# Building the transposed adjacency from groups of 25 destinations in a GNN and MoE kernel

## The diff under test

Destinations are cut into 25 groups of G = 25. A matrix product with a triangle of ones ranks, for each group, the chunks that touch it, and the first U = 5 of them are chosen by two more products, which bring source and destination columns of the chosen chunks. For each group VectorE makes two one-hots of 125 x 5 x 125 (source within its block; source block and destination within the group), and five matmuls give 25 columns of the transposed adjacency for all five source blocks. Addresses are fixed. If a group touches over five chunks, a loop does further rounds. The normalised h0 is written by ScalarE instead of VectorE. SyncE's wait for the last block of A is gone, since the buffers of the weights lie on nothing of this stage any more. The addition of x and h0 comes behind the last diagonal.

```diff
@@ sync
             for i in range(2):
                 sp.dma_start(w1[i][:], w1_of[i]).then_inc(s_w1[i], 16)
-            sp.wait_ge(s_adj, T)
             for i in range(2):
                 sp.dma_start(w2[i][:], w2_of[i]).then_inc(s_w2[i], 16)
...
@@ scalar
-            a_copy(0)
-            for b in range(1, T):
-                a_copy(b)
-                at_copy(b - 1)
...
+            block_copy(0)
+            act.wait_ge(s_var, 1)
+            sc.activation(vroot[0:P, :], veps[0:P, :], ACT.Sqrt).then_inc(s_root, 1)
+            act.wait_ge(s_nrm, 1)
+            for t in range(T):
+                sc.activation(h0[:, t, :], x_sb[:, t, :], ACT.Identity, bias=negm[:, t:t + 1],
+                              scale=rstd[0:P, t:t + 1]).then_inc(s_h0, 1)
+            act.wait_ge(s_pre, PRE)
+            block_copy(1)
+            for b in range(2, T):
+                agg_copy(b - 2)
+                block_copy(b)
             agg_copy(T - 2)
             agg_copy(T - 1)
@@ vector
+            dve.wait_ge(s_rank, 1)
             dve.wait_ge(s_cst, 7)
...
+            link(v.scalar_tensor_tensor(rank[:], touch[:], -FAR, ps[0:C, 6, 0:NG], ALU.mult, ALU.add))
+            choose(0).then_inc(s_sel, 1)
+
+            def columns():
+                v.tensor_copy(col_s[:], ps[0:P, 6, 128:128 + NV])
+                return v.tensor_tensor(col_m[:], ps[0:P, 6, 256:256 + NV], grp_of[:], ALU.subtract)
+
+            def group_onehots(g, slot):
+                c = slice(g * U, (g + 1) * U)
+                for one, iota, col in ((one_s, iota_s, col_s), (one_m, iota_m, col_m)):
+                    last = v.tensor_tensor(one[slot][:], iota[:].unsqueeze(1).broadcast_to([P, U, P]),
+                                           col[:, c].unsqueeze(2).broadcast_to([P, U, P]), ALU.is_equal)
+                last.then_inc(s_sm, 1)
+
+            def block_onehots(b, first=0, end=GB):
+                for g in range(b * GB + first, b * GB + end):
+                    if g >= NSM:
+                        dve.wait_ge(s_vis, g - NSM + 1)
+                    group_onehots(g, g % NSM)
...
-            windows(0)
-            more_sources(0)
-            more_sources(1)
-            windows(1)
-            more_sources(2)
-            windows(2)
+            block_onehots(0)
...
             dve.wait_ge(s_x, 16)
-            layernorm(h0, x_sb, 1, s_h0)
+            layernorm(None, x_sb, 1, None)
+            v.scalar_tensor_tensor(negm[:], mv[0:P, :, 0], -1.0, rstd[0:P, :], ALU.mult, ALU.mult).then_inc(s_nrm, 1)
...
             dve.wait_ge(s_pre, PRE)
             v.memset(hT[:, :, N:NP], 0.0).then_inc(s_hpad, 1)
-            for b in range(2, T):
-                if b >= 3:
-                    more_sources(b)
-                    windows(b)
-                at_diag(b - 2)
...
+            for b in range(1, T):
+                block_onehots(b, 0, 2)
+                at_diag(b - 1)
+                block_onehots(b, 2, GB)
             at_diag(T - 1)
+            dve.wait_ge(s_round, 1)
+            more_rounds = dve.value_load(rounds_i[0:1, 0:1], min_val=0, max_val=XROUNDS)
+            with dve.If(more_rounds > 0):
...
+            v.tensor_tensor(x_sb[:], x_sb[:], h0[:], ALU.add).then_inc(s_acc0, 1)
@@ tensor
+            t_.matmul(ps[0:C, 6, 0:NG], before[0:C, 0:C], touch[:], start=True, stop=True)
+            t_.matmul(ps[:, 6, 64:64 + NG], ones_b[0:C, :], touch[:], start=True, stop=True).then_inc(s_rank, 1)
+
+            def chosen_columns(code):
+                for at, of in ((128, src_s), (256, code_m)):
+                    last = t_.matmul(ps[0:P, 6, at:at + NV], of[:], sel[:].rearrange("c g u -> c (g u)"),
+                                     start=True, stop=True)
+                last.then_inc(s_col, 1)
+
+            def visit(g, slot, q):
+                at = ps[0:P, q + g % GB // 4, g % GB % 4 * P:(g % GB % 4 + 1) * P]
+                for u in range(U):
+                    last = t_.matmul(at, one_s[slot][:, u, :], one_m[slot][:, u, :], start=(u == 0), stop=(u == U - 1))
+                last.then_inc(s_vis, 1)
...
+            visits(0)
+            visits(1)
+            pe.wait_ge(s_round, 1)
+            more_rounds = pe.value_load(rounds_i[0:1, 0:1], min_val=0, max_val=XROUNDS)
+            for b in range(2, T):
+                block_aggregate(b - 2)
+                visits(b)
+            block_aggregate(T - 2)
+            block_aggregate(T - 1)
+            with pe.If(more_rounds > 0):
...
```

More of the change, by code:

```diff
@@ L36, in gnn_moe_kernel @@
     KH = H // 128
-    U = 11
-    CP = -(-C // U) * U
+    G = 25
+    NG = N // G
+    GB = P // G
+    U = 5
+    NV = NG * U
+    NSM = 8
+    XROUNDS = -(-C // U) - 1
     HALF = 313
@@ L92, in gnn_moe_kernel @@
         rH0 = Region(T * D * 4)
-        rAT = Region(T * N * 4)
+        rAT = Region(12500)
         rHT = Region(T * D * 4)
         rRaw = Region(2 * 8192)
-        rWin = Region(CP * P * 2)
-        rOh = Region(CP * N * 2)
+        rWin = Region(22000)
+        rOh = Region(110000)
         m = rMisc.place
         ident = m("ident", [128, 128], f32)
-        iota16 = m("iota16", [128, N], i16)
         vrows = m("vrows", [3 * (KH + KD), 128], f32)
@@ L105, in gnn_moe_kernel @@
         ones_b = m("ones_b", [P, 128], bf16)
-        zero_b = m("zero_b", [P, P], bf16)
         before = m("before", [P, P], bf16)
@@ L111, in gnn_moe_kernel @@
         pidx = m("pidx", [128, 1], f32)
[L112 to L115, removed]
         cmin = m("cmin", [C, 1], f32)
         cmax = m("cmax", [C, 1], f32)
[L118 to L127, removed]
+        grp_lo = m("grp_lo", [C, NG], f32)
+        grp_hi = m("grp_hi", [C, NG], f32)
+        touchf = m("touchf", [C, NG], f32)
+        touch = m("touch", [C, NG], bf16)
+        rank = m("rank", [C, NG], f32)
+        iota_u = m("iota_u", [C, U], f32)
+        grp_of = m("grp_of", [P, NV], f32)
+        iota_s = m("iota_s", [P, P], i16)
+        iota_m = m("iota_m", [P, P], i16)
+        steps = m("steps", [1, XROUNDS], f32)
+        more = m("more", [1, XROUNDS], f32)
+        most = m("most", [1, 2], f32)
+        rounds_i = m("rounds_i", [1, 1], i32)
+        negm = m("negm", [P, T], f32)
         st6 = m("st6", [128, T, 6], f32)
@@ L155, in gnn_moe_kernel @@
         aT = [rAT.place(f"aT{i}", [P, T, P], f32) for i in range(2)]
-        ablk = rAT.place("ablk", [P, N], f32)
         rAT.rewind()
@@ L184, in gnn_moe_kernel @@
         w1 = [rRaw.place(f"w1_{i}", [128, KD, 512], f32) for i in range(2)]
-        win = rWin.place("win", [P, CP, P], bf16)
+        one_s = [rWin.place(f"one_s{i}", [P, U, P], bf16) for i in range(NSM)]
+        one_m = [rWin.place(f"one_m{i}", [P, U, P], bf16) for i in range(NSM)]
         rWin.rewind()
@@ L207, in gnn_moe_kernel @@
         ring += w1 + w2 + [ring_x]
+        src_s = rRt.place("src_s", [C, P], f32)
+        src_t = rRt.place("src_t", [C, P], f32)
+        code_m = rRt.place("code_m", [C, P], f32)
+        sel = rRt.place("sel", [C, NG, U], f32)
+        col_s = rRt.place("col_s", [P, NV], f32)
+        col_m = rRt.place("col_m", [P, NV], f32)
+        assert rRt.at - rRt.start <= 5120
+        rRt.rewind()
         onehot = [rOh.place("onehot0", [P, T, 2, 128], bf16), rRt.place("onehot1", [P, T, 2, 128], bf16)]
@@ L242, in gnn_moe_kernel @@
         s_a = sem("scalar_step")
[L243 to L247, removed]
+        s_edgef, s_touch, s_rank, s_code, s_sel, s_col, s_round = (sem(n) for n in (
+            "edges_float", "groups_touched", "chunk_ranks", "edge_codes", "chunk_choice", "chosen_columns", "rounds"))
+        s_vecT, s_sm, s_vis, s_atc, s_at, s_h0, s_nrm, s_xs = (sem(n) for n in (
+            "vectors_T", "group_onehots", "group_visited", "aT_copied", "aT_ready", "h0_ready", "norm_ready", "extra_round"))
         s_agg, s_hT, s_hpad = (sem(n) for n in ("aggregated", "hT_ready", "hT_padded"))
@@ L260, in gnn_moe_kernel @@
         s_lv = sem("extra_step")
-        s_acc = sem("base_sum")
+        s_acc, s_acc0 = sem("base_sum"), sem("first_sum")
         s_sg, s_su, s_sd = sem("shared_gate"), sem("shared_up"), sem("shared_down")
@@ L374, in _ @@
             g = nc.gpsimd
-            g.iota(iota16[:], pattern=[[1, N]], base=0, channel_multiplier=0).then_inc(s_cst, 1)
+            imp = dict(allow_small_or_imprecise_dtypes=True)
+            g.iota(grp_lo[:], pattern=[[G, NG]], base=0, channel_multiplier=0, **imp).then_inc(s_cst, 1)
+            g.iota(grp_hi[:], pattern=[[G, NG]], base=G, channel_multiplier=0, **imp).then_inc(s_cst, 1)
+            g.memset(before[:], 1.0).then_inc(s_cst, 1)
+            pool.wait_ge(s_cst, 3)
+            g.affine_select(out=before[:], in_=before[:], compare_op=ALU.is_gt, fill=0.0, base=0,
+                            pattern=[[1, P]], channel_multiplier=-1).then_inc(s_cst, 1)
+            g.memset(ones_b[:], 1.0).then_inc(s_cst, 1)
+            g.iota(iota_u[:], pattern=[[1, U]], base=-int(FAR), channel_multiplier=0, **imp).then_inc(s_cst, 1)
```

(260 more changed lines are left out.)

2 lines of the change are left out of this document (removed).

## The computation

```
h0  = layernorm(x)
agg = segment_sum(h0[src], dst)            # equals A @ h0, A[d, s] = number of edges s -> d
h   = (1 + eps) * h0 + agg
h   = relu(batch_norm(h @ W1 + b1))        # 512 -> 1024
h   = relu(batch_norm(h @ W2 + b2))        # 1024 -> 512
x   = x + h0 + h
y   = layernorm(x)
out = x + shared experts (2) + 64 routed experts, top 6 of each row, on y
```

## Where the time went without the edit

| | |
|---|---|
| median of 3 runs | 833.97 us (833.4 to 834.65) |
| profiled execution | 833.87 us, span 832.1 us |
| TensorE busy | 758.2 us (91%) |
| VectorE busy | 287.0 us (34%) |
| ScalarE busy | 197.1 us (24%) |
| DMA rate in the first six slices of 20.8 us, GB/s | 223, 103, 1, 1, 209, 412 |

### One profiled run, no edit

One profiled execution on the slowest core, in us unless ns is written; L12 is line 12 of the kernel. 1 busy time (PEld: TensorE's weight loads), 2 busy tenths in 40 slices (PEclk: granted clock), 3 DMA queues, 4 the chain that ended last, 5 costly groups with the idle time before them and its releaser, 6 DMA issues. The chain is left out here.

```text
span 832.1 us, 18524 instructions
## 1 busy us (share of the span) xinstructions
PE 758.2 (91%) x7234; PEld 498.7 (60%) x7234; DVE 287.0 (34%) x904; ACT 197.1 (24%) x502; POOL 174.2 (21%) x154
## 2 busy tenths in 40 slices
PE   0799999998899999999999999999999999999920
PEld 0467777756566666666666665555666666565510
DVE  7776035268733344322221222222212222221003
ACT  0021124123133333333322222212222222222200
POOL 5000000001122333222231322323213223232210
PEclk9999999999999999999999999999999999999975
DMA  7300592123399999999999999999999999999933
GB/s 223 103 1 1 209 412 79 60 102 122 122 307 341 362 366 366 364 350 358 376 376 335 383 371 390 379 374 389 369 388 392 372 389 390 376 387 374 378 99 120
DMA packets 60395, 242.45 MB, mean 291 GB/s; under 512 B 7065, under 2 KB 7229, under 8 KB 43416
## 3 DMA queue, kind: packets, MB, share of 16 engines
q1 hardware_dynamic: 47790, 215.16, 67.6%
q0 software_dynamic: 11488, 22.83, 11.6%
q10 hardware_dynamic: 1034, 3.30, 1.0%
HBM read 225.72 MB, written 15.54 MB: 290 GB/s over the span
## 5 line engine op out<-in xcount | busy, mean ns | idle before, releaser
L418 POOL DMA_INDIRECT xg<-x_tab,idx_sb x64 | 71.5, 1116 | 585.0 <-DVE idx_sb L919 259.4
L1363 PE MATMUL ps<-ring,xT 128*64 128x256 f32 x1296 | 157.7, 386 | 0.6 <-ACT xT L585 0.6
L1363 PEld LDWEIGHTS ps<-ring,xT 128*64 128x64 f32 x1296 | 88.6, 137 | 44.7 <-issue 4.7
L429 POOL DMA_INDIRECT out_tab<-ysb,idx_sb x64 | 92.0, 1438 | 40.3 <-issue 21.3
L917 DVE TENSOR_REDUCE gates<-ps 128x1 f32<-128x3 f32 (+1 forms) x62 | 10.0, 162 | 255.5 <-PE ps L1270 254.8
L605 ACT ACTIVATE ysb<-ps 64x256 f32<-64x256 f32 x64 | 24.2, 378 | 304.2 <-PE ps L1363 179.2
L1363 PE MATMUL ps<-ring,hTj 128*64 128x256 f32 x624 | 75.4, 384 | 0.0
L1363 PE MATMUL ps<-w,xT 128*64 128x256 f32 x608 | 73.4, 383 | 0.0
L885 DVE TENSOR_TENSOR onehot<-iotaAB,slotv 125x640 bf16<-125x640 f32 (+1 forms) x64 | 67.2, 1051 | 1.1 <-PE ps L1278 1.0
L1363 PEld LDWEIGHTS ps<-ring,hTj 128*64 128x64 f32 x624 | 42.3, 137 | 29.8 <-issue 11.3
L975 DVE SCALAR_TENSOR_TENSOR hs<-hs,gates,ps 128x256 f32<-128x256 f32 x64 | 30.8, 481 | 72.0 <-PE ps L1363 38.1
(11 more groups left out here) (254 smaller groups left out, 880.3 us busy)
## 6 DMA issues: line engine op xcount, KB each, us to landing
ring<-in_L_ffn_Wg SPq DMA_DIRECT2D x41, 1024.0 KB
ring<-in_L_ffn_Wu SPq DMA_DIRECT2D x40, 1024.0 KB
ring<-in_L_ffn_Wd SPq DMA_DIRECT2D x39, 1024.0 KB
w<-in_L_ffn_Wd SPq DMA_DIRECT2D x20, 1024.0 KB
w<-in_L_ffn_Wg SPq DMA_DIRECT2D x19, 1024.0 KB
w<-in_L_ffn_Wu SPq DMA_DIRECT2D x19, 1024.0 KB
ring_x<-in_L_ffn_Wu SPq DMA_DIRECT2D x5, 1024.0 KB
ring_x<-in_L_ffn_Wd SPq DMA_DIRECT2D x5, 1024.0 KB
```

Source lines behind the costliest of these rows:

```text
L418: g.indirect_dma_start(out=xg[j % NX][0:CAPS[j], :], out_offset=None, in_=x_tab, in_offset=bass.IndirectOffsetOnAxis(ap=idx_sb[0:CAPS[j], ...
L429: g.indirect_dma_start(out=out_tab[h], out_offset=bass.IndirectOffsetOnAxis(ap=idx_sb[0:CAPS[j], j:j + 1].bitcast(u32), axis=0), in_=ysb[h ...
L1363: last = t_.matmul(ps[h * BIG:(h + 1) * BIG, bank, 0:AW], big(k), w[:, k, h * AW:(h + 1) * AW], start=(k == 0), stop=(k == KD - 1))
```

## Expected

VectorE was to bound the stage: zero-fill to 38 us, plus 30.4 us of blocks and diagonals, then last visits, aggregates and a copy, to 78.9 us, 23 us earlier than 102.4 us. Forecast 811 us, range 803 to 823 us.

## On the chip

Change in run time: -3.8%.

The kernel after takes 802.96 us (median of 4 runs, 800.67 to 805.22) against 834.31 us for the kernel before on the same chip (833.4 to 836.36): a ratio of 0.9621, 95% interval 0.9581 to 0.966. It is 31.35 us faster. The profiled executions have spans of 832.1 us before and 798.9 us after, 33.2 us apart; this is more than 31.35 us because the one profiled after was the fastest of its four runs (800.67 us).

A forecast was written before the change was run, and what follows sets the result against it.

The forecast's parts named there:

- The rest of the kernel moves unchanged: MoE and batch-norm tail of 730 us, TensorE almost never idle: its end moves with the end of the aggregation.
- The end of the stage before, taken as 102.4 us: Kernel before: last aggregate copied out at 101.77 + 0.59 us, with the first W1 product following at once.
- The zero-fill of the tables, expected to end at 38 us: Fill that VectorE awaits before clearing `hT`: ends at 38 us, against 33.45 us before, sharing DMA engines with the weights.
- VectorE bounds the stage after: Aggregation stage: VectorE's comparisons set its time, 0.72 us per 625 elements, two per group, 36 us for 25 groups.
- Four blocks and their diagonals: VectorE after the zero-fill: four blocks of 7.25 us and four diagonals of 0.35 us, 30.4 us, to 68.4 us.
- Two aggregates of 4.7 us and one copy of 0.6 us at the end: End of the aggregation stage: these follow last visits of 0.5 us and bring the stage to 78.9 us.
- The 55 us of comparisons: Kernel before: source rows and windows take some 55 us, against 36 us for the 25 groups after.
- Block 0 ready by 16 us and layer norm by 24 us: Start of the stage on VectorE: block 0 compared by 16 us, layer norm statistics (3.1 us and small steps) by 24 us.
- The weights arriving early are worth nothing: Weights no longer held back by SyncE: no gain from them, as the ring was full before it was needed.

## Review

### Why the gain was larger than predicted

**What the gain is made of.** The main cause is that the work on the adjacency left dynamic loops. With the first chunks and rounds of the old kernel written in as constants and its loops on TensorE and VectorE unrolled, it took 814.85 us against 833.96, that is 19.1 of the 31.35 us. The same 220 matmuls fell from 45.4 to 33.0 us: a pair of 500 and 125 columns took 0.28 instead of 0.42 us, with no register operations between the matmuls any more (0.39 us a pair inside a round before) and no branch between the rounds (0.56 us). The idle time ahead of the blocks fell from 11.2 to 6.3 us; what stayed is the wait for VectorE's search. The slower clock is not the main reason. It was granted at 0.88 on average from 33 to 62 us before, but the last block, at 1.00 (2.4 GHz), still took 9.3 us for its 44 matmuls (81.56 to 90.81), and 6.13 us with constants. The remaining 12 us come with all the rest of the change: 125 columns a chunk instead of 625, no copy and transpose of A, the layer norm's last step on ScalarE, and the weights released early. With the weights held back the new kernel took 3.2 us more. With the matmuls of each group issued four times (62,500 columns, near the 68,750 of before) it took 812.31 us (one run) and began the product with W1 10.8 us later, so the columns seem to be the largest part. How the 12 us divide was not tried.

**The rest of the kernel moves unchanged: right.** From the first product with W1 (which follows the aggregation) to the end it is 724.2 us before and 724.3 us after.

**The end of the stage before, taken as 102.4 us: wrong.** The prediction took the copy of an aggregate (`hT`) at 101.77 us for the last, with W1 right behind it. There are five blocks; that was the fourth, and the fifth copy ran from 107.24 to 107.83 us, with W1 at 107.88 us. This step alone left out 5.5 us of gain.

**The zero-fill of the tables, expected to end at 38 us because the weights share the DMA engines: wrong.** It ended at 33.6 us, as before (33.45 us), and the step cost another 4.4 us. With the weights held back until the last group was built it ended no sooner: VectorE was let through some 0.6 us later. The weights stand behind x and W1 on SyncE's queue: up to 33.4 us only 2.0 of their 13 MB had moved, and next to nothing of it before 24 us, when 0.5 of the fill's 3.16 MB were left. What does set the pace of the fill stays open. W1 was forecast 102.4 - 78.9 = 23.5 us earlier (the prediction says 23). With the 5.5 and 4.4 us that makes 33.4 us, and 33.3 were measured.

**VectorE bounds the stage after: right, and sized right.** A comparison of 625 elements was expected to take 0.72 us and came every 0.72 us (in strict proportion to 1.5 us for 1,375 elements it would be 0.68). Four blocks and their diagonals were put at 30.4 us, and VectorE ran from 33.63 to 63.55 us without a gap. Two aggregates of 4.7 us and one copy of 0.6 us at the end were 9.15 and 0.59 us. From the end of the fill to W1 40.9 us were forecast and 41.0 measured, in part by luck: the last copy was over after 40.1 us, and a skipped branch that the prediction left out took the other 0.9 us. The 55 us of comparisons that it gave the old kernel are not in the trace, where the groups that make source rows and windows add up to 45.3 us (19.7, 10.1 and 15.5); the forecast does not use them.

**Block 0 ready by 16 us and layer norm by 24 us: half right.** The comparisons of block 0 were over at 16.4 us, but x landed only at 25.7 us, so the normalisation was over at 31 us. It stood behind the wait for the fill only 2.5 us later, so it cost nothing.

**The weights arriving early are worth nothing: only nearly right.** With the weights held back the kernel took 806.17 us (805.38 to 807.42) against 802.96 (800.67 to 805.22). The weights were not late, as TensorE waited 0.5 us in all for them. In the profiled run TensorE stood 4.08 us ahead of W1, behind the branch around the extra rounds, while DMA ran at some 400 GB/s; with the weights landed earlier it stood 1.51 us. The trace's records of single instructions show the branch itself: 6.06 us with the weights held back, 3.50 us in the kernel after, 3.61 us with the matmuls issued four times. In each lies one transfer of 16 KB of instructions. It begins 3.6, 1.0 and 1.0 us after the branch, and the branch ends 1.5, 1.5 and 1.4 us after it has landed, so the difference is how long the transfer took to begin. The Trainium skill (Runtime: NRT & Kernel Launch, section Instruction fetch mechanics) says that a taken branch to a target outside the fetched window forces a DMA fetch of instructions, "an ifetch stall". The trace agrees, with these transfers and with the dependence on DMA traffic (6.06 against 3.50 us); that they carry TensorE's instructions is inferred from the times, as the profile names no engine for them.

### What to carry to other kernels

Dense TensorE rows are not proof that the array is the limit: divide a loop's time by its matmuls and compare with the same shape unrolled. Here a dynamic loop with computed addresses took half as much again (0.42 against 0.28 us a pair). Choosing what to visit by data (a rank, a one-hot product) lets all addresses be fixed, and a skipped loop can hold the rare remainder, at 0.9 us here between the last copy and W1. When a stage's end is taken from a timeline, count its blocks first. Before a transfer is said to be slowed by another, look at what stands ahead of that other in its own queue.

### What the runs showed of the hardware

- Register operations between matmuls cost TensorE time even at the full granted clock: a pair of 500 and 125 columns took 0.39 us inside a round of the dynamic loop and 0.28 us unrolled. The loop's branch left 0.56 us idle, and two register loads ahead of the first block took 1.27 and 1.21 us.
- The fill of 3.16 MB ended at 33.6 us with 2.0 MB of weights beside its last part, at 33.45 us in the kernel before and at 34.3 us with the weights held back.
- A branch around a body that is skipped takes longer when DMA is busy: 6.06 us at some 400 GB/s, 3.50 and 3.61 us with DMA almost idle. A 16 KB transfer of instructions lies in each; TensorE stood 4.08, 1.51 and 1.70 us.
